# Down stage: the second quantisation of the outlier columns for two tiles at once, four rounded tiles kept, loops written out

## What was changed

`round_outliers` now handles one tile for tiles 0 and 1, and two adjacent tiles in each call from tile 2 on: every step covers 256 outlier columns, or 16 scales, in one instruction. The first step of the old chain, which takes the rounded outliers, is done for each tile by itself at the end of `round_h`. Four rounded tiles are kept in SBUF in place of two, and the magnitudes of the second tile of a pair lie 128 columns further on in PSUM. VectorE rounds both tiles of the next pair before one call of the outlier steps, with the lower half of an even tile between the two roundings and that of the odd tile behind the outlier steps. The order of the lists of the other engines changes too: ScalarE does magnitudes (t+3), upper half (t+1), y (t-1), and GpSimd does rescaling (t+2), final (t-1), division (t+4). TensorE does the product of tile 0 ahead of the transposition of tile 1, and that of tile 1 ahead of the transposition of tile 2. The loops over pairs are written out.

```diff
-        hA = [XG[:, i * HID:(i + 1) * HID] for i in range(2)]
+        hA = [XG[:, i * HID:(i + 1) * HID] for i in range(4)]
...
         MG = PS[:, 3:6, :].rearrange("p b c -> p (b c)")
-        o_q = MG[:, HID:HID + SELECT]
-        o_r, o_m = MG[:, 0:SELECT], MG[:, SELECT:2 * SELECT]
-        o_top, o_inv = MG[:, 2 * SELECT:2 * SELECT + OUT_N], MG[:, 2 * SELECT + OUT_N:2 * SELECT + 2 * OUT_N]
-        o_t = XG[:, 2 * HID:2 * HID + SELECT]
-        o_s, o_rs = (XG[:, 2 * HID + SELECT + i * OUT_N:2 * HID + SELECT + (i + 1) * OUT_N] for i in range(2))
+        PAIR_N = 2 * SELECT
+        o_q, o_r, o_m = (MG[:, i * PAIR_N:(i + 1) * PAIR_N] for i in range(3))
+        o_top, o_inv = (MG[:, 3 * PAIR_N + 2 * i * OUT_N:3 * PAIR_N + 2 * (i + 1) * OUT_N] for i in range(2))
+        o_t = XG[:, 4 * HID:4 * HID + PAIR_N]
+        o_s, o_rs = (XG[:, 4 * HID + PAIR_N + 2 * i * OUT_N:4 * HID + PAIR_N + 2 * (i + 1) * OUT_N] for i in range(2))
+
+        def magnitudes(u):
+            return MG[:, u * SELECT:u * SELECT + HID]
+
+        def rounded(ii, u):
+            return hA[ii % 2 * 2 + u]
+
         HT = PS[:, 0:3, :].rearrange("p b c -> p (b c)")
 
         RCP = (NT - 1) * TOK
-        assert 2 * HID + SELECT + 2 * OUT_N <= RCP and HB <= P and HID + SELECT <= 3 * 512
+        assert 4 * HID + PAIR_N + 4 * OUT_N <= RCP and HB <= P and HID + SELECT <= 3 * 512
...
             def times_scale_h(ii, u):
                 t = ii * 2 + u
-                A = hA[u][:, 0:NORMAL]
+                A = rounded(ii, u)[:, 0:NORMAL]
                 since(pool, h_rounded[u], ii + 1)
                 nc.gpsimd.tensor_tensor(blk(A), blk(A), bc(h_blk[:, bass.ds(t * HB, HB - OUT_N)], HB - OUT_N),
                                         ALU.mult).then_inc(h_rescaled[u], 1)
...
                 for u in range(2):
                     i2, u2, a2 = later(ii, u, 2)
                     i4, u4, a4 = later(ii, u, 4)
+                    if a2 <= ahead:
+                        times_scale_h(i2, u2)
                     if u == 1:
                         final(ii, 0)
-                    elif not (isinstance(ii, int) and ii == 0):
+                    elif ii > 0:
                         final(ii - 1, 1)
-                    if a2 <= ahead:
-                        times_scale_h(i2, u2)
                     if a4 <= ahead:
                         over_scale(i4, u4)
 
...
             over_scale(1, 0)
             times_scale_h(0, 1)
             over_scale(1, 1)
-            passes_ahead(pool, down_pass)
+            for ii in range(PAIRS):
+                down_pass(ii, min(2, PAIRS - 1 - ii))
...
             def h_transpose(ii, u):
                 since(pe, h_rescaled[u], ii + 1)
-                since(pe, h_outliers[u], ii + 1)
+                since(pe, h_outliers, ii + 2 if ii else u + 1)
                 if u == 1:
                     since(pe, h_upper[0], ii + 1)
                     since(pe, h_lower_ready[0], ii + 1)
...
             def down_pass(ii, ahead):
                 for u in range(2):
                     i1, u1, a1 = later(ii, u, 1)
-                    if a1 <= ahead:
+                    first = ii == 0
+                    if a1 <= ahead and not first:
                         h_transpose(i1, u1)
                     down(ii, u)
+                    if first:
+                        h_transpose(i1, u1)
 
             h_transpose(0, 0)
-            passes_ahead(pe, down_pass)
+            for ii in range(PAIRS):
+                down_pass(ii, min(2, PAIRS - 1 - ii))
 
...
                 t = ii * 2 + u
                 since(act, h_divided[u], ii + 1)
                 if u == 1:
-                    since(act, h_outliers[0], ii + 1)
+                    since(act, h_kept, ii * 2 + 1)
+                if ii == 0:
+                    since(act, h_outliers, u)
                 else:
-                    since(act, h_outliers[1], ii)
-                nc.scalar.activation(MG[:, 0:HID], H[:, bass.ds(t * HID, HID)], ACT.Abs,
+                    since(act, h_outliers, ii + 1)
+                nc.scalar.activation(magnitudes(u), H[:, bass.ds(t * HID, HID)], ACT.Abs,
                                      scale=MAG_SCALE).then_inc(h_magnitudes, 1)
 
             def h_hi(ii, u):
...
                 for u in range(2):
                     i1, u1, a1 = later(ii, u, 1)
                     i3, u3, a3 = later(ii, u, 3)
+                    if a3 <= ahead:
+                        h_magnitude(i3, u3)
+                    if a1 <= ahead:
+                        h_hi(i1, u1)
                     if u == 1:
                         y_scaled(ii, 0)
-                    elif not (isinstance(ii, int) and ii == 0):
+                    elif ii > 0:
                         y_scaled(ii - 1, 1)
-                    if a1 <= ahead:
-                        h_hi(i1, u1)
-                    if a3 <= ahead:
-                        h_magnitude(i3, u3)
 
             h_magnitude(0, 0)
             h_magnitude(0, 1)
             h_hi(0, 0)
             h_magnitude(1, 0)
-            passes_ahead(act, down_pass)
+            for ii in range(PAIRS):
+                down_pass(ii, min(2, PAIRS - 1 - ii))
             y_scaled(PAIRS - 1, 1)
...
-            ROUND_STEPS, CHAIN_STEPS = 1, 14
+            ROUND_STEPS, CHAIN_STEPS = 1, 13
             LEAST = MAG_LEAST * MAG_SCALE
 
             def round_h(ii, u):
 
                 t = ii * 2 + u
-                A = hA[u]
-                T = lambda lo, n: H[:, bass.ds(t * HID + lo, n)]
+                A, M = rounded(ii, u), magnitudes(u)
                 since(dve, h_magnitudes, t + 1)
-                since(dve, h_transposed[u], ii)
+                since(dve, h_transposed[u], ii - 1)
                 ch = Chain(dve, h_round_steps, t * ROUND_STEPS, ROUND_STEPS)
-                ch.step(stt(A, MG[:, 0:HID], LEAST, T(0, HID), ALU.max, ALU.add))
-                stt(A[:, 0:NORMAL], MG[:, 0:NORMAL], LEAST, A[:, 0:NORMAL], ALU.max, ALU.subtract,
+                ch.step(stt(A, M, LEAST, H[:, t * HID:(t + 1) * HID], ALU.max, ALU.add))
+                stt(A[:, 0:NORMAL], M[:, 0:NORMAL], LEAST, A[:, 0:NORMAL], ALU.max, ALU.subtract,
                     reverse1=True).then_inc(h_rounded[u], 1)
                 ch.close()
-
-            def round_outliers(ii, u):
-                t = ii * 2 + u
-                A = hA[u]
-                T = lambda lo, n: H[:, bass.ds(t * HID + lo, n)]
-                ch = Chain(dve, h_outlier_steps, t * CHAIN_STEPS, CHAIN_STEPS)
                 since(dve, h_rounded[u], ii + 1)
-                ch.step(stt(o_q, MG[:, NORMAL:HID], LEAST, A[:, NORMAL:HID], ALU.max, ALU.subtract, reverse1=True))
-                s = h_blk[:, bass.ds(t * HB + HB - OUT_N, OUT_N)]
-                ch.step(tt(o_r, T(NORMAL, SELECT), o_q, ALU.subtract))
-                ch.step(nc.vector.tensor_reduce(o_top, blk(o_r), AX_X, ALU.max, apply_absolute_value=True))
-                ch.step(stt(o_inv, o_top, 1.0 / FP8_MAX, s, ALU.mult, ALU.mult))
-                ch.step(ts(o_s, o_inv, SCALE_FLOOR, None, ALU.max))
-                ch.step(nc.vector.reciprocal(o_inv, o_s))
-                ch.step(tt(o_rs, o_inv, s, ALU.mult))
-                ch.step(tt(blk(o_t), blk(o_r), bc(o_rs, OUT_N), ALU.mult))
-                ch.step(ts(o_m.bitcast(I32), o_t.bitcast(I32), EXPONENT, None, ALU.bitwise_and))
-                ch.step(ts(o_m, o_m, ROUND_FP8, ROUND_FP8_LEAST, ALU.mult, ALU.max))
-                ch.step(tt(o_t, o_t, o_m, ALU.add))
-                ch.step(tt(o_m, o_t, o_m, ALU.subtract))
-                ch.mark(tt(blk(o_q), blk(o_q), bc(s, OUT_N), ALU.mult))
-                ch.step(tt(blk(o_t), blk(o_m), bc(o_s, OUT_N), ALU.mult))
+                stt(o_q[:, u * SELECT:(u + 1) * SELECT], M[:, NORMAL:HID], LEAST, A[:, NORMAL:HID], ALU.max, ALU.subtract,
+                    reverse1=True).then_inc(h_kept, 1)
+
+            def round_outliers(lo, n):
+
+                hi, w, nb = lo + n, n * SELECT, n * OUT_N
+                c = lo % 2 * SELECT
+                tiles = lambda ap: ap.rearrange("p (t c) -> p t c", t=n)
+                blocks = lambda ap: ap.rearrange("p (t b e) -> p t b e", t=n, e=BLK)
+                q, r, m, t, top = o_q[:, c:c + w], o_r[:, 0:w], o_m[:, 0:w], o_t[:, 0:w], o_top[:, 0:nb]
+                inv, s2, rs = o_inv[:, 0:nb], o_s[:, 0:nb], o_rs[:, 0:nb]
+                ch = Chain(dve, h_outlier_steps, (lo if lo < 2 else lo // 2 + 1) * CHAIN_STEPS, CHAIN_STEPS)
+                since(dve, h_kept, hi)
+                s = tiles(h_blk[:, lo * HB:hi * HB])[:, :, HB - OUT_N:HB]
+                ch.step(tt(tiles(r), tiles(H[:, lo * HID:hi * HID])[:, :, NORMAL:HID], tiles(q), ALU.subtract))
+                ch.step(nc.vector.tensor_reduce(top, blk(r), AX_X, ALU.max, apply_absolute_value=True))
+                ch.step(stt(tiles(inv), tiles(top), 1.0 / FP8_MAX, s, ALU.mult, ALU.mult))
+                ch.step(ts(s2, inv, SCALE_FLOOR, None, ALU.max))
```

(52 more changed lines are left out.)

## What the kernel has to compute

```python
def _fp8_block_qdq(v):                       # blocks of 16 columns
    s = max(max|block| / 448, 1e-8)
    q = (vb / s).astype(float8_e4m3fn).astype(float32) * s
def _quant_act(x2d, reorder_index, select_num):      # select_num = 128
    g = jnp.maximum(jnp.max(jnp.abs(x2d)) / GSCALE_DIV, 1e-08)
    xr = (x2d / g)[:, reorder_index]
    n = xr.shape[1] - select_num
    normal = _fp8_block_qdq(xr[:, :n])
    outl = xr[:, n:]
    q1 = _fp8_block_qdq(outl)
    q2 = _fp8_block_qdq(outl - q1)
    A = jnp.concatenate([normal, q1, q2], axis=1)
    return (A, g)
h = jax.nn.silu(gate) * up                   # gate, up: A @ W.T * g
Am, gm = _quant_act(h, ri_mid, SELECT)
y = Am @ _quant_w(w_down, ri_mid, SELECT).T * gm
x = x + tanh(g_ffn[0]) * y
```

## Baseline

| what | value |
|---|---|
| time, median of 3 runs | 819.61 us (817.48 to 822.43) |
| the profiled execution: time, span | 819.53 us, 817.5 us |
| busy over the whole span | VectorE 78%, TensorE 76%, ScalarE 44%, GpSimd 40% |
| down stage, first rounding to last matmul | 647.61 to about 812.3 us |
| 700 to 720 us, of 20 us | VectorE 18.33, TensorE 18.38, ScalarE 6.62, GpSimd 13.53 us busy |
| starts of `round_h` in the steady part | 703.82, 713.15, 722.46: 9.32 us a tile |
| starts of the transpositions of tiles 0 to 4 | 655.18, 665.60, 676.23, 685.27, 694.70 us |
| start of the transpositions of tile 14 | 787.62 us |
| ScalarE, one tile | magnitudes 1.32, upper half 1.23 and 0.26, y 0.67 us |
| ScalarE starts beside the rows of the last section | magnitudes 702.36, y 703.62, upper half 714.78 us |
| TensorE, one tile | transpositions 1.23 us to the first matmul, matmuls about 7.15 us |
| granted TensorE clock | 0.50 from 655 to 665 us, 0.53 from 665 to 670, 1.00 from 670 to 800 us |

### Its profile

How to read it: one execution, slowest core, us unless ns; L and a number is a source line. 1 busy time by engine, 2 the same in 40 slices (tenths; PEclk the granted TensorE clock), 3 DMA queues, 4 the chain that set the end, 5 groups by cost and what they waited for, 6 DMA issues and landing times.

```text
span 817.5 us, 13657 instructions
## 1 busy us (share of the span) xinstructions
PE 624.4 (76%) x4488; PEld 356.4 (44%) x4488; DVE 636.1 (78%) x1227; ACT 363.7 (44%) x459; POOL 327.8 (40%) x332
## 2 busy tenths in 40 slices
PE   0650067888888888654799999999999259999997
PEld 0540044455454545443355555555555134444443
DVE  0899869678787878787678878878885789999990
ACT  0562167898988888852211121121121124333331
POOL 6945521455555555421312112112110256666631
PEclk9885579899999999895799999999999769999999
DMA  5843651122222121146200000000000001111111
GB/s 152 344 173 135 211 187 52 34 75 67 71 66 81 57 81 58 35 130 206 69 35 1 0 0 0 0 0 0 1 26 1 0 0 53 51 64 51 51 53 65
DMA packets 35827, 55.93 MB, mean 68 GB/s; under 512 B 6240, under 2 KB 20576, under 8 KB 35280
## 3 DMA queue, kind: packets, MB, share of 16 engines
q1 hardware_dynamic: 31648, 37.19, 14.0%
q0 software_dynamic: 4144, 18.29, 6.3%
HBM read 30.94 MB, written 18.22 MB: 60 GB/s over the span
## 4 chain that ended last, share of the span: by engine, by line
DVE 46%; PE 27%; issue 12%; ACT 7%; DMA 3%; POOL 2%; DVEq 1%; SPq 1%; POOLq 0%; ACTq 0%
PE PS L928 19%; DVE H L1372 4%; DVE XG L1661 3%; DVE XG L1662 3%; DVE mixed L1346 3%; DVE XG L1264 2%; DVE H L1268 2%; DVE mixed L1697 2%; PE PS L747 2%; ACT H L1094 2%; DVE w_gu L1300 1%; DVE H L1365 1%; POOL w_down L475 1%; ACT H L1066 1%; DVE H L1279 1%
## 5 line engine op out<-in xcount | busy, mean ns | idle before, releaser
L928 PE MATMUL PS<-w_gu,mixed 128*128 128x464 f16 (+1 forms) x1152 | 230.1, 359 | 5.6 <-DVE mixed L1565 4.6
L928 PEld LDWEIGHTS PS<-w_gu,mixed 128*128 128x128 f16 x1152 | 112.4, 98 | 115.1 <-issue 8.8
L980 PE MATMUL PS<-w_down,qa_all 128*128 128x512 f16 (+1 forms) x352 | 105.4, 381 | 0.0
L512 POOL TENSOR_TENSOR H<-H 128x1024 f16<-128x1024 f32 x32 | 78.5, 2452 | 57.4 <-ACT H L1100 56.7
L1346 DVE TENSOR_REDUCE mixed<-PS 128x2 f32<-128x1024 f32 x64 | 78.0, 1218 | 9.1 <-PE PS L747 4.2
L571 POOL TENSOR_TENSOR qa_all<-qa_all,a_blk 128x512 f32<-128x512 f32 x16 | 16.9, 1057 | 156.1 <-DVE qa_all L1486 156.1
L1174 ACT ACTIVATE mixed<-PS,sc 128x464 f32<-128x464 f32 (+1 forms) x48 | 30.6, 637 | 105.4 <-PE PS L928 105.4
L1094 ACT ACTIVATE H<-PS 128x1024 f32<-128x1024 f32 x64 | 65.7, 1026 | 19.4 <-PE PS L772 18.1
L1572 DVE SCALAR_TENSOR_TENSOR H<-PS,sc,mixed 128x464 f32 (+3 forms) x48 | 33.3, 694 | 45.2 <-ACT mixed L1174 45.0
L1100 ACT CAST H<-H 128x1024 f16<-128x1024 f32 x64 | 66.9, 1046 | 1.5
L980 PE MATMUL PS<-w_down,mixed 128*128 128x512 f16 (+1 forms) x176 | 66.9, 380 | 0.0
(11 more groups left out here) (184 smaller groups left out, 1198.5 us busy)
## 6 DMA issues: line engine op xcount, KB each, us to landing
H<-XG SPq DMA_DIRECT2D x192, 32.0 KB, 1.8
wt_scratch<-H SPq DMA_DIRECT2D x10, 512.0 KB, 2.7
H<-in_x SPq DMA_DIRECT2D x16, 256.0 KB, 5.1
qa_all<-in_ctx_in SPq DMA_DIRECT2D x16, 256.0 KB, 2.7
x_scratch<-H SPq DMA_DIRECT2D x16, 256.0 KB, 2.0
xt_scratch<-H SPq DMA_DIRECT2D x16, 256.0 KB, 3.0
xg<-x_scratch SPq DMA_DIRECT2D x16, 256.0 KB, 2.7
out_y<-xg SPq DMA_DIRECT2D x16, 256.0 KB, 2.1
```

The costliest lines, as they stand in the source:

```text
L512: nc.gpsimd.tensor_tensor(p_lo[slot], p32[half], p_hi[slot], ALU.subtract).then_inc(p_lower_ready[half], 1)
L928: last = nc.tensor.matmul(PS[:, 2 * w + slot, 0:w_n], a[u][:, jt * P:(jt + 1) * P], b[:, cc:cc + w_n], start=(k == 0), stop=(k == 3 * NT - 1))
L980: last = nc.tensor.matmul(PS[:, 6 + u, :], a[u][0:r, it * P:(it + 1) * P], b[0:r, it * N:(it + 1) * N], start=(k == 0), stop=(k == 3 * IT ...
```

## A guess before measuring

The prediction took a closed loop of 19.85 us a pair to bound the kernel: tile 2 at 685, six loops to 804, then 24, 5.2 and 2 us. It stated 834 us, 8 times in 10 between 824 and 839.

## Timing with the edit

New time over old: 1.0205, so slower.

The kernel after takes 835.55 us (median of 4 runs), the kernel before beside it 818.65 us; the ratio is 1.0205, with a 95% interval of 1.0162 to 1.0248. The change makes the kernel 2% slower.

The account below looks back on a forecast made before the run.

Parts of the forecast that it names:

- VectorE sets the pace: Steady part of the kernel before: VectorE takes 9.32 us a tile, while TensorE needs about 8.4 and waits 0.81.
- The merged chain: VectorE's outlier steps for two tiles done together: about 5.45 us in place of 8.04.
- ten wide steps: Steps of VectorE's chain: merging two tiles adds about 0.13 us to each, where doing it twice added 0.3.
- The loop: From one even transposition to the next, through ScalarE, GpSimd and VectorE: 19.85 us a pair, 1.2 more than before.
- the magnitudes with their hand-overs: Link of the loop between the odd tile's division and its rounding: 1.56 us.
- the step from y to the final addition: Link of the loop from ScalarE's y to GpSimd's final addition: 0.84 us.
- The start loses: First tiles: tile 2 waits for the outliers of tile 3, its transposition at 685 us, not 676.2.
- The strongest way to end not slower: Loop through GpSimd does not bind; pairs at 16.8 us win 11 us against 8.5 lost at the start; 817 us.
- The sum, 834 us: Whole kernel: tile 2 at 685, six loops to tile 14 at 804, a span near 833, then the time.
- 24, 5.2 and 2: After tile 14: 24 us to the last matmul, 5.2 as before to the span's end, 2 more for the time.

## Afterwards

### Why the prediction was right

The main cause of the 2% loss is a closed loop through four engines that the new order of the lists makes: a round of waits in which each pair's transposition waits, in the end, for the one before. The division of the odd tile 2k+5 stands behind the final addition of tile 2k in GpSimd's list, and y of tile 2k behind the upper half of tile 2k+2 in ScalarE's list; and VectorE rounds both tiles of a pair before their outlier steps. So the outlier steps of the next pair wait for the transposition of this one. With the division put ahead of the final addition and nothing else changed, the kernel took 817.19 us in place of 835.55 us, and a pair 16.65 us in place of 19.6 us. With y put ahead of the upper half instead, it took 817.46 us. Either cut leaves a kernel that is no slower than the one before. The second cause is the start: tile 2 is transposed 8.4 us later behind tile 0 than before, which the faster pairs, with the loop cut, just pay for.

Step by step, as the prediction of 834 us had it:

1. *In the kernel before VectorE sets the pace, at 9.32 us a tile, and merging takes its work below TensorE's.* Right. With the loop cut, TensorE was busy for all of the 83.3 us from tile 4 to tile 14, and VectorE for 74.7 us. TensorE's 33 matmuls of 512 columns take 7.12 us in the chain of that kernel, 216 ns each, at a granted clock of 1.00, the level of 2.4 GHz. The Trainium skill, on the page "TensorE: Matmul & The Clock Gate", section "Wait — 56ns, not 53.3ns?", states 215.7 ns from start to start for 512 columns at that clock; the trace agrees.

2. *The merged chain takes 5.45 us in place of 8.04.* The prediction's own terms, 4.02 us for one tile and 0.13 us more for each of ten wide steps, come to 5.32, so that 0.13 of the 5.45 has no term. It took 5.29 us, 0.43 us for a step of 256 columns where 128 took 0.30. With the two tiles done singly in the same order the chains took 7.76 us and the kernel 854.26 us, so the saving is real and lies in the loop. The Trainium skill, on the page "VectorE: DVE Perf Modes", section "The DRAIN you can't avoid", says that the next instruction does not start until the pipe is empty, with or without a semaphore between, but that one which is not held starts earlier. The trace agrees for dependent steps: the next one starts 0.03 us behind the end of a step, at 0.33 us from start to start with 128 columns and 0.46 us with 256. It also has the exception: a step that did not need the one before it, which lasted 0.43 us, started 0.34 us after it. So twice the columns cost 1.4 times the time, and the rest is what merging wins.

3. *The loop takes 19.85 us a pair, 1.2 more than before, and VectorE idles some 4 us in it.* Right in every link, and 0.5 us too long. The loop from tile 4 to tile 6 took 19.32 us, of which 1.44 from the transposition to the upper half, 1.27 to y, 0.77 to the final addition, 1.23 to the division, 2.57 to the magnitudes, 1.35 to the rounding, 3.45 to the merged chain, 5.29 for it, and 1.95 to the next transposition. VectorE waited 3.74 us for the magnitudes. The terms that were too long are the magnitudes with their hand-overs (1.38 from the end of the division in place of 1.56), the merged chain (5.29 in place of 5.45), the upper half (1.27 in place of 1.38) and the step from y to the final addition (0.77 in place of 0.84). For the chain, a single one took 3.89 us in the kernel before with its loops written out, where 4.02 had been read in its loop; for the others the reason is not shown. The six pairs from tile 2 to tile 14 took 19.56 us on average: four took 19.3 us, the one from tile 6 took 19.64 and the one from tile 10 took 20.51 us. The transposition of tile 10 ran at half the clock, as these two stretches show (length, busy us by engine with TensorE first, granted clock third from the end), before and from its start at 761.26 us:

```profile
758.70:761.20 2.50, 0.09 (x1) 0.00 (x0) 2.47 (x7) 1.32 (x1) 1.07 (x1) 0.92 0.26 93
761.20:763.80 2.60, 2.54 (x12) 2.47 (x13) 2.57 (x2) 0.00 (x0) 0.00 (x0) 0.50 0.00 0
```

   TensorE was idle for 2.47 us ahead of it, and then the granted clock was 0.50, the level of 1.2 GHz. The transposition took 2.58 us in place of 1.39, and the upper half started 2.62 us after it in place of 1.44. So a wait in this loop can lengthen the loop a second time. I had not counted this.

4. *The start loses, because tile 2 waits for the outliers of tile 3; its transposition was put at 685 us.* Right in size, and in part in cause. It came at 683.71 us, 29.44 us behind tile 0 in place of 21.05. The timeline of the kernel after shows what precedes it:

```profile
669.16 0.30 DVE L1681 SCALAR_TENSOR_TENSOR PS<-PS,XG 128x128 f32<-128x128 f32 x1
...
669.55 1.32 ACT L1226 ACTIVATE PS<-H 128x1376 f32<-128x1376 f32 x1 [3.53 <-DVE PS L1681]
...
671.52 1.23 ACT L1233 CAST qa_all<-PS 128x1280 f16<-128x1280 f32 x1 [0.65 <-PE PS L977]
...
672.94 1.62 DVE L1720 TENSOR_TENSOR mixed<-PS,qa_all 128x512 f16<-128x512 f32 x3 [3.47 <-ACT qa_all L1234]
...
678.11 0.43 DVE L1695 TENSOR_TENSOR PS<-H,PS 128x256 f32<-128x256 f32 x1
683.06 0.42 DVE L1711 TENSOR_TENSOR XG<-PS,XG 128x256 f32<-128x256 f32 x1
...
683.71 1.37 PE L977 MATMUL PS<-ident,XG 128*128 128x128 f32 x11
```

   After the rounding of tile 2 VectorE waits 3.47 us for the upper half of tile 1, rounds tile 3, and only then goes through the merged steps, which end at 683.48 us. TensorE's product of tile 1, which had waited for the lower half taken after the same 3.47 us, ends as late: the transposition follows it at 683.71 us without idle time. So the outlier steps of tile 3 are not the only thing that held tile 2. TensorE's order by itself is little of it: with tile 1 transposed ahead of the product of tile 0 the distance was still 28.60 us, and VectorE still waited 2.75 us for that upper half, which ScalarE makes behind the magnitudes of tile 3. With tiles 2 and 3 done singly and the first pass of all engines in the old order, tile 2 followed tile 0 by 21.06 us again. ScalarE's order was not put back alone, so how the 8.4 us divide between it and the pairing stays open. With tiles 2 and 3 singly, tile 4, the first of the first merged pair, came 13.72 us behind tile 3 and was still 4.3 us late against the kernel before, of the 7.4 us that it had been late with tiles 2 and 3 merged and the division ahead of the final addition.

5. *The strongest way to end not slower: the loop does not bind, pairs run at TensorE's 16.8 us, and the time is 817 us.* This is what happened in both kernels with the loop cut (817.19 and 817.46 us), at 16.65 and 16.76 us a pair. The gain that one expects of merging is there, 2.0 us a pair against the kernel before, and is spent on the start. The 8.5 us that this way put at the start would be 8.8 by the prediction's own 685 less 676.2 us; 8.4 were measured.

6. *What I left out: that the written-out loops save time by themselves.* The kernel before with its loops written out and two of the new orders, its outlier steps still tile by tile, took 815.83 us, ratio 0.9946, with 9.05 us a tile in place of 9.32. The kernel before has 9.05 us too where its passes are written out, so this is the loops and not the orders. The prediction held in spite of this, as the saving lies in hand-overs on VectorE, and part of it made the merged chain of step 3 shorter than forecast. That run also shows that the order of y and the final addition costs nothing while VectorE works tile by tile: the outlier steps of tile 6 then do not wait for the rounding of tile 7, and with it not for the division that stands behind the final addition of tile 2.

7. *The sum, 834 us.* Its terms (685, six loops of 19.85, 24, 5.2 and 2) come to 835.3 us, 1.3 more than was stated. In the profiled execution of 834.86 us tile 2 came 1.3 us sooner than forecast, the six pairs took 117.4 us in place of 119.1, but from tile 14 to the end of the span it took 30.81 us in place of 29.2 (the kernel before has 29.88), and the time lay 2.96 us above the span in place of 2. The loop was right as a mechanism; that the time came within 2 us is in part luck, as misses of up to 1.7 us cancel.

### What to carry to other kernels

Before a list of an in-order engine is rearranged, follow each new edge round until it returns to its start, and compare the sum of the loop with the busiest engine; here the pace was set by a loop through four engines, none of them busy all the time, because on one that was busy for 39% of the span a division that nothing held back stood behind an addition that waited. Put work that depends on nothing late ahead of work that waits for the end of the pipeline. When two tiles are merged into one step, count the filling too: the first result comes only when both inputs are there, and with seven merged pairs and the loop cut the start cost 7.7 us up to tile 4, the new order on ScalarE and TensorE included, and merging won 7.3 us from there to tile 14, both against the kernel with written-out loops and the outlier steps tile by tile.

### What the runs showed of the hardware that was not expected

Inside the loop over pairs, two steps of VectorE that address a tile by the loop's register followed their predecessors later than the same steps with the loops written out: 0.44 against 0.34 us, and 0.46 against 0.33 us, at equal durations of the instructions. In all it came to 0.27 us a tile, 2.7 us for the ten tiles rounded in the loop; the median with the loops written out and two orders changed was 3.7 us (0.5%) lower. That the register is the reason is not shown: other steps that use it lost nothing.

Nearly equal idle times of TensorE ahead of the transpositions lowered the granted clock by unequal amounts. In the kernel after, the transposition of tile 12 took 1.39 us at a granted clock of 1.00 behind 2.24 us of idle time; those of tiles 6, 10 and 14 took 1.71, 2.58 and 1.97 us at 0.77, 0.50 and 0.67 behind 2.47 or 2.48 us. With the merge undone, at 3.2 to 6.0 us of idle time, five of six took 2.58 us at 0.50, and the sixth 1.97 us at 0.67 behind 4.52 us.
